# Expert stage of a sequence model on one core: gates kept by expert in DRAM and broadcast back, the next group prepared earlier, wide products issued as column halves

**Profile.** One profiled execution on the slowest core, in us unless ns is written; L12 is line 12 of the kernel. 1 busy time (PEld: TensorE's weight loads), 2 busy tenths in 40 slices (PEclk: granted clock), 3 DMA queues, 4 the chain that ended last, 5 costly groups with the idle time before them and its releaser, 6 DMA issues. The chain is left out here.

```text
span 1444.1 us, 34415 instructions
## 1 busy us (share of the span) xinstructions
PE 1219.1 (84%) x12899; PEld 813.3 (56%) x12899; DVE 976.2 (68%) x1822; ACT 891.0 (62%) x1534; POOL 566.4 (39%) x612
## 2 busy tenths in 40 slices
PE   0141379977499999999999999998999999999998
PEld 0041364455277777777777777785444444444443
DVE  0179658954566667677777767665777778778774
ACT  2010016721277777777777777775777778777775
POOL 5778117941102222222222221112555655655653
PEclk9999989988699999999999999998999999999999
DMA  4721130012000000000000000000000000000000
GB/s 52 126 62 21 30 118 1 0 46 62 1 2 2 2 0 0 0 0 0 0 0 0 0 0 0 1 2 1 7 7 7 12 6 6 11 6 6 11 6 12
DMA packets 52781, 22.59 MB, mean 16 GB/s; under 512 B 35059, under 2 KB 50841, under 8 KB 52697
## 3 DMA queue, kind: packets, MB, share of 16 engines
q1 hardware_dynamic: 49525, 18.53, 5.8%
q0 software_dynamic: 3200, 3.28, 1.3%
HBM read 18.37 MB, written 3.43 MB: 15 GB/s over the span
## 5 line engine op out<-in xcount | busy, mean ns | idle before, releaser
L1474 ACT ACTIVATE m_G<-m_PH,B1S,SC 128x400 f32<-128x400 f32 x512 | 309.6, 690 | 69.8 <-PE m_PH L1517 69.8
L1060 ACT ACTIVATE a_AT<-a_PS,SC 100x800 f32<-100x800 f32 x256 | 237.4, 928 | 49.3 <-PE a_PS L1107 44.9
L888 DVE TENSOR_TENSOR a_TS<-a_PTT,a_TS 64x400 f16<-64x400 f32 x256 | 146.4, 572 | 87.0 <-ACT a_TS L1039 83.1
L1107 PE MATMUL a_PS<-a_TS,a_H 128*64 128x200 f16 (+1 forms) x2048 | 200.0, 250 | 0.0
L1107 PE MATMUL a_PS<-a_TS,a_L 128*64 128x200 f16 (+1 forms) x2048 | 199.9, 250 | 0.0
L1195 PE MATMUL a_PO<-a_AT,a_U 100*64 100x200 f32 x2048 | 196.3, 332 | 0.0
L1532 PE MATMUL m_PY<-m_G,W2S 128*64 128x400 f32 x1024 | 194.6, 502 | 0.0
L1516 PE MATMUL m_PH<-m_H,W1S 128*128 128x400 f16 x512 | 172.5, 337 | 0.0
L1436 POOL TENSOR_TENSOR m_ACC<-m_ACC,m_YW 128x400 f32<-128x400 f32 x112 | 116.7, 1042 | 141.8 <-DVE m_YW L1375 141.8
L1517 PE MATMUL m_PH<-m_L,W1S 128*128 128x400 f16 x512 | 171.8, 335 | 0.0
L1039 ACT CAST a_TS<-a_PTT 64x400 f16<-64x400 f32 x256 | 123.9, 484 | 65.1 <-PE a_PTT L1107 61.9
(11 more groups left out here) (227 smaller groups left out, 2308.4 us busy)
## 6 DMA issues: line engine op xcount, KB each, us to landing
T<-kernels_dram SPq DMA_DIRECT2D x32, 312.5 KB
out_dram<-m_OUT SPq DMA_DIRECT2D x16, 200.0 KB
Z<-in_L_tok_item_emb_dram,IDX POOLq DMA_INDIRECT x100, 3.4
W1N<-in_L_ffn_W_dram SPq DMA_DIRECT2D x2, 512.0 KB
POS<-in_L_tok_pos_emb_dram SPq DMA_DIRECT2D x2, 350.0 KB
W1R<-in_L_ffn_W_dram SPq DMA_DIRECT2D x1, 512.0 KB
W2S<-in_L_ffn_W_dram SPq DMA_DIRECT2D x1, 512.0 KB
D1Z<-in_L_tok_d_w_dram SPq DMA_DIRECT2D x2, 128.0 KB
```

The source lines that it names most:

```text
L888: nc.vector.tensor_tensor(ts[other, h % 2, :], PTT[own, 0:NC], ts[own, h % 2, :], ALU.subtract).then_inc(sem("a_tlow"), 1)
L1060: nc.scalar.activation(AT[k][:], PS[k % 2][0:S, :, 0:NC], ACT.Tanh, scale=SC[0:S, 0:1]).then_inc(sem("a_tanh"), 1)
L1107: last = nc.tensor.matmul(out[lo:hi], w[:, lo:hi], x, **flags)
L1474: nc.scalar.activation(G[e % 2][:, k, c, :], PH[i][:, 0:NC], ACT.Gelu, bias=B1S[:, e, c:c + 1], scale=SC[:, 2:3]).then_inc(sem("m_gelu"), 1)
```

**Starting point.**

- time, median of 3 (lowest to highest): 1443.17 us (1442.78 to 1443.34)
- the profiled execution's own time, its span: 1445.95 us, 1444.1 us
- busy in the span: PE, DVE, ACT, POOL: 1219.1, 976.2, 891.0, 566.4 us
- granted TensorE clock, share of full speed, mean: 0.977
- expert stage: first gelu, last output transposes: 993.76 us, 1439.47 us
- gelu, 512 of 128 partitions by 400: 690 ns each by the page
- transfers of the whole span: 52781 packets, 22.59 MB

**Task.**

```python
def _L0_ffn_ref(x, Wr, br, ln_g, ln_b, W1, b1, W2, b2):      # x: layernorm(h), E=8 experts, D=64, H=256
    xt = x.reshape(N, D)
    logits = xt @ Wr + br
    probs = jax.nn.softmax(logits, axis=-1)
    top_p, top_idx = jax.lax.top_k(probs, 2)
    weights = top_p / top_p.sum(axis=-1, keepdims=True)
    mu = xt.mean(axis=-1, keepdims=True)
    var = ((xt - mu) ** 2).mean(axis=-1, keepdims=True)
    xn = (xt - mu) * jax.lax.rsqrt(var + LN_EPS)
    xe = xn[None, :, :] * ln_g[:, None, :] + ln_b[:, None, :]
    h = jax.nn.gelu(jnp.einsum('end,edh->enh', xe, W1) + b1[:, None, :], approximate=False)
    y = jnp.einsum('enh,ehd->end', h, W2) + b2[:, None, :]
    y_tok = jnp.transpose(y, (1, 0, 2))
    sel = jnp.take_along_axis(y_tok, top_idx[:, :, None], axis=1)
    return (weights[:, :, None] * sel).sum(axis=1)
...
    h = h + _L0_ffn_ref(_layernorm(h, axis=-1), ...)
```

**Patch.**

- The gates of a group are stored to a DRAM scratch, ordered by expert (four stores of two experts each, 4-byte elements), and read back broadcast over 64 partitions, twice for each pair of experts. The transposes of the gates, ScalarE's copy of them, the selector product, its PSUM bank and VectorE's copy out of PSUM go away.
- The free bank makes the expert output `PY` double; `down` waits for the multiplication of two experts back instead of one.
- The preparation of the next group (`scale`, `transpose_in`, `high`, `low`, `logits`, `route`) stands three experts earlier in each engine's order, and centring and squares belong to the group after next.
- `up`, `logits` and both transposes become pairs of products with at most 64 weight columns each; the transposes become products with the identity.

```diff
@@ -773,16 +771,22 @@
                     nc.scalar.copy(EH2[b][:, i, :], PT[i][:, 0:NC]).then_inc(sem("m_h2"), 1)
             return square, high
 
+        def column_halves(out, w, x, m, **flags):
+
+            for lo in range(0, m, HID):
+                hi = min(lo + HID, m)
+                last = nc.tensor.matmul(out[lo:hi], w[:, lo:hi], x, **flags)
+            return last
+
         def expert_norm_tensor(pe, PT):
             def transpose_in(g, b):
                 pe.wait_ge(sem("m_norm"), g + 1)
-                if not first(g):
-                    pe.wait_ge(sem("m_wt"), g)
-                if not isinstance(g, int) or g >= 2:
-                    pe.wait_ge(sem("m_out"), g - 1)
+                if not isinstance(g, int) or g >= 3:
+                    pe.wait_ge(sem("m_out"), g - 2)
                 for t in range(GT):
-                    last = nc.tensor.transpose(PT[t // 4][:, (t % 4) * S:(t % 4 + 1) * S],
-                                               EXN[b][:, t, :, :], EYE[0:S, 0:S])
+                    last = column_halves(PT[t // 4][:, (t % 4) * S:(t % 4 + 1) * S],
+                                         EXN[b][:, t, :, :].rearrange("s d h -> s (d h)"), EYE[0:S, 0:S], P,
+                                         start=True, stop=True)
                 last.then_inc(sem("m_xt"), 1)
             return transpose_in
...
@@ -1273,45 +1277,75 @@
...
-            WG = sb(st, "m_WG", [S, GT, EXPERTS])
-            WP = sb(st, "m_WP", [S, GT, P], F16)
-            EYE16 = sb(st, "m_EYE16", [S, S], F16)
-            WT = two("m_WT", [P, 2, NC], F16)
+            WG = sb(st, "m_WG", [S, EXPERTS * GT])
             G = two("m_G", [P, 2, 2, NC])
-            WBS = two("m_WBS", [P, NC])
+            WBS = sb(st, "m_WBS", [P, EXPERTS, NC])
             YW = two("m_YW", [P, NC])
...
             PT = [pb(st, f"m_PT{i}", [P, 512]) for i in range(2)]
-            PL = PT[0]
+            PL = PT[1]
             PH = [pb(st, f"m_PH{i}", [P, 512]) for i in range(4)]
-            PY = pb(st, "m_PY", [P, 512])
-            PW = pb(st, "m_PW", [P, 512])
-            PW16 = PT[1][:, 0:NC].bitcast(F16)
+            PY = [pb(st, f"m_PY{i}", [P, 512]) for i in range(2)]
...
-                for g in range(GROUPS):
+                def store(g):
                     sp.wait_ge(sem("m_out"), g + 1)
...
+
+                def gates(g):
+                    flat = turn_dram[g].rearrange("s h -> (s h)")
+                    by_token = flat.rearrange("(n s) -> s n", s=S)
+                    by_expert = flat.rearrange("(e k c) -> e k c", e=EXPERTS, k=2)
+                    sp.wait_ge(sem("m_wg"), g + 1)
+                    with nc.allow_non_contiguous_dma(reason="gates by expert"):
+                        for j in range(EXPERTS // 2):
+                            pair = slice(2 * j * GT, (2 * j + 2) * GT)
+                            sp.dma_start(by_token[:, pair], WG[:, pair]).then_inc(sem(f"m_gates_stored{j}"), 16)
+                    for j in range(EXPERTS // 2):
+                        pair = slice(2 * j, 2 * j + 2)
+                        if g > 0:
+                            sp.wait_ge(sem("m_yw"), EXPERTS * (g - 1) + 2 * j + 2)
+                        sp.wait_ge(sem(f"m_gates_stored{j}"), 16 * (g + 1))
+                        for k in range(2):
+                            sp.dma_start(WBS[k * HID:(k + 1) * HID, pair, :],
+                                         by_expert[pair, k, :].partition_broadcast(HID)
+                                         ).then_inc(sem(f"m_gates_loaded{j}"), 16)
+
+                for g in range(GROUPS):
+                    if g >= 2:
+                        store(g - 2)
+                    gates(g)
...
@@ -1357,22 +1391,19 @@
...
-                        link(v.tensor_tensor(WG[:], OH1[:], OH2[:], ALU.add))
                         if not first(g):
-                            dve.wait_ge(sem("m_wt_ps"), g)
-                        link(v.tensor_copy(WP[:, :, 0:EXPERTS], WG[:]))
-                        v.tensor_tensor(WP[:, :, HID:HID + EXPERTS], WG[:], WP[:, :, 0:EXPERTS],
-                                        ALU.subtract).then_inc(sem("m_wp"), 1)
-
-                def weigh(n, e):
-
-                    dve.wait_ge(sem("m_w"), n + 1)
-                    nc.vector.tensor_copy(WBS[e % 2][:], PW[:, 0:NC]).then_inc(sem("m_wbs"), 1)
-                    dve.wait_ge(sem("m_wbs"), n + 1)
+                            for j in range(EXPERTS // 2):
+                                dve.wait_ge(sem(f"m_gates_stored{j}"), g * 16)
+                        v.tensor_tensor(WG[:].rearrange("s (e t) -> s t e", t=GT), OH1[:], OH2[:],
+                                        ALU.add).then_inc(sem("m_wg"), 1)
+
+                def weigh(n, e, g):
+
+                    dve.wait_ge(sem(f"m_gates_loaded{e // 2}"), (g + 1) * 32)
                     dve.wait_ge(sem("m_y"), n + 1)
                     if late(n):
                         dve.wait_ge(sem("m_acc"), n - 1)
-                    nc.vector.scalar_tensor_tensor(YW[e % 2][:], PY[:, 0:NC], B2S[:, e:e + 1], WBS[e % 2][:],
+                    nc.vector.scalar_tensor_tensor(YW[e % 2][:], PY[e % 2][:, 0:NC], B2S[:, e:e + 1], WBS[:, e, :],
                                                    ALU.add, ALU.mult).then_inc(sem("m_yw"), 1)
...
@@ -1400,27 +1432,27 @@
...
                         if exists(nxt):
-                            if e == 2:
-                                squares(nxt, nb)
-                            if e == 3:
+                            if e == 0:
                                 scale(nxt, nb)
-                            if e == 4:
+                            if e == 1:
                                 low(nxt, nb)
+                        if exists(g + 2) and e == 7:
+                            squares(g + 2, b)
                         if e > 0:
-                            weigh(n - 1, e - 1)
+                            weigh(n - 1, e - 1, g)
                         elif exists(g - 1):
-                            weigh(n - 1, EXPERTS - 1)
-                        if exists(nxt) and e == 0:
-                            centre(nxt, nb)
-                        if exists(nxt) and e in (4, 5, 7):
-                            route(nxt, nb, (4, 5, 7).index(e))
-                pipelined(dve, GROUPS, 2, [(begin, 0), (main, 1)])
-                weigh(GROUPS * EXPERTS - 1, EXPERTS - 1)
+                            weigh(n - 1, EXPERTS - 1, g - 1)
+                        if exists(g + 2) and e == 5:
+                            centre(g + 2, b)
+                        if exists(nxt) and e in (1, 2, 4):
+                            route(nxt, nb, (1, 2, 4).index(e))
+                in_order(dve, begin, main)
+                weigh(GROUPS * EXPERTS - 1, EXPERTS - 1, GROUPS - 1)
...
@@ -1435,35 +1467,31 @@
...
                         if exists(nxt):
-                            if e == 2:
-                                rstd(nxt, nb)
+                            if e == 0:
+                                logit_scale(nxt, nb)
                             if e == 3:
-                                logit_scale(nxt, nb)
-                            if e == 6:
                                 exponent(nxt, nb)
+                        if exists(g + 2) and e == 7:
+                            rstd(g + 2, b)
                         if e > 0:
                             accumulate(n - 1, e - 1, b)
                         elif exists(g - 1):
                             accumulate(n - 1, EXPERTS - 1, nb)
-                pipelined(pool, GROUPS, 2, [(begin, 0), (main, 1)])
+                in_order(pool, begin, main)
...
@@ -1474,18 +1502,17 @@
...
                 def main(g, b):
-                    nxt, nb = g + 1, 1 - b
                     for e in range(EXPERTS):
                         gelu(g * EXPERTS + e, e)
-                        if e == 0:
-                            weights(g, b)
-                        if exists(nxt):
-                            if e == 1:
-                                square(nxt, nb)
-                            if e == 3:
-                                high(nxt, nb)
-                pipelined(act, GROUPS, 2, [(main, 1)])
+                        if exists(g + 1) and e == 0:
+                            high(g + 1, 1 - b)
+                        if exists(g + 2) and e == 6:
+                            square(g + 2, b)
+                in_order(act, begin, main)
...
@@ -1495,53 +1522,38 @@
...
-                        o = PL[0:S, t * EXPERTS:(t + 1) * EXPERTS]
-                        nc.tensor.matmul(o, EH2[b][:, t // 4, cols], WRS[:], start=True, stop=False)
-                        last = nc.tensor.matmul(o, EL2[b][:, t // 4, cols], WRS[:], start=False, stop=True)
+                        o = PL[:, t * EXPERTS:(t + 1) * EXPERTS]
+                        column_halves(o, EH2[b][:, t // 4, cols], WRS[:], S, start=True, stop=False)
```

(135 more changed lines are left out.)

**Estimate beforehand.** TensorE was taken to bound the expert stage; 3.2 us saved a group plus about 0.5 from gate transposes, less 1.2 to 1.4, nets 2.3 to 2.6, or 37 to 42 over 16 groups: 1403 us, range 1389 to 1420.

**After the run.** Run time went up by 15.3%.

The changed kernel takes 1665.86 us, the kernel before 1442.97 us in the same comparison: 1.1535 times as long, 95% interval 1.1522 to 1.1549. The forecast was 1403 us. The loss of 223 us lies in the expert stage: GpSimd's first addition of the first group starts at 1030.30 us instead of 1006.84, and the fifteen groups behind it take 40.7 us each instead of 27.3.

A forecast was written before the change was run, and what follows sets the result against it.

The forecast's parts named there:

- what its slots cost: TensorE, one expert: eight `up` products 1.35 us, gap 0.10, selector product 0.19, `down` with the way back 1.44.
- an expert would fall from 3.09 to 2.69 us: TensorE, expert stage: selector slot 0.19 and two gaps of 0.10 go; 21.5 us a group instead of 24.7.
- The price of the transposes as float32 products: TensorE, each group: input transposes need 1.3 us instead of 0.74, output transposes some 0.4 more than now.
- up to 0.4 more was feared: TensorE, each group: twice as many logit products cost up to 0.4 us more.
- A period of about 24.8 us: Expert stage: new time per group, with ScalarE and VectorE staying below it; 37 to 42 us saved over 16 groups.
- "A few tenths" for VectorE's bursts: Expert stage: VectorE's bursts may cost a few tenths of a us although VectorE stays below the new period.
- no gain but no loss either: Start of the expert stage: no gain expected, since the first gates now wait for DRAM.
- The gates' way over DRAM: Each group's 6400 four-byte elements: stores some 7 us, perhaps 12 with latencies and reads, against about as long available.
- The forecast's rival: Gate stores: four-byte writes cost three times these reads, loop over 29 us a group, about 1475 us; slower side 0.08.

**Why the prediction was wrong.**

The main cause of the measured outcome: the gates are stored to DRAM in 6400 packets of 4 bytes a group. They occupy the DMA queue for about 19 us (1203 to 1222 in one group, at 3 GB/s), the reads stand behind them, and the gates' way from VectorE over DRAM back to their first use takes 29.5 us. Since routing for the next group stands behind the first use of the gates in VectorE's order, this way and the 11.1 us up to the next ready gates add up to a circle of 40.6 us a group, where the kernel without transfers needs under 26. With the same bytes stored in runs of 64 bytes, and every wait kept, the kernel took 1417.06 us instead of 1665.86: 249 us less, which is more than the whole loss of 223.

- That TensorE bounds the stage before, and what its slots cost: right. It was busy for 27.16 of 27.27 us of a group.
- That an expert would fall from 3.09 to 2.69 us, because halves side by side cost no more than a whole product and the gaps around the 64-column products vanish: right. Measured 2.70 us (1200.22 to 1202.92 in the changed kernel) wherever TensorE did not wait; with whole products again, and no transfers, the gaps of 0.10 us were back and an expert took 2.96. The Trainium skill states in TensorEngine Tiling (Array Packing), Key Properties, that changing the tiling mode, not just the tile, drains TensorE. The traces agree: the two changes of an expert cost 0.26 us.
- The price of the transposes as float32 products, 1.3 us for the input and 0.4 more than now for the output: right within 0.13 us. Measured 1.43 (0.74 before) and 0.87 (0.48 before); the logits took 0.43 us, less than the 0.8 before, where up to 0.4 more was feared.
- A period of about 24.8 us if the gates arrive in time, and 37 to 42 us saved: off by 0.8 us a group. With no transfers it was 25.6 us, and the kernel took 1419.31 us, 24.9 us less than the 1444.21 of the kernel before beside it. The term that was missed is TensorE's wait of 1.1 to 1.3 us for the scaled tokens: sums of squares, inverse root on GpSimd behind an addition of 1.04 us, and 2.05 us of scaling reach from 1205.61 to 1211.30 of that run, while TensorE was ready for the transposes at about 1210.1. "A few tenths" for VectorE's bursts was too little; the cheaper logits hid part of the miss, since TensorE's work alone came to 24.2 us. That another place of the scaling would take the wait away was not tried. Another 5.9 us went at the start of the stage (first addition at 1012.75 us instead of 1006.84), where the forecast had no gain but no loss either.
- The gates' way over DRAM, some 7 us of stores and 12 in all: this is the step that failed. The stores were priced by a gather of 4-byte elements from DRAM to SBUF, about 10000 packets in 12 us; while it ran it made 1466 packets per microsecond. The stores of 4-byte elements to DRAM ran at 358 per microsecond. They took 19 us and not 7, and from their end to the first use it took some 9 us more, where 5 had been left for the latencies and the reads: 29.5 us and not 12. The other side of the comparison was right: with 64-byte runs 13.4 us lay between ready gates and their first use, about the 12 of the forecast. The Trainium skill's DMA: Bandwidth & Descriptors, Rules for kernel authors, says that a strided last dimension becomes one descriptor per element and should be made contiguous. The packet counts agree: the whole program made 174122 packets, and 78123 with the stores in runs of 64 bytes, 6000 fewer a group.
- The forecast's rival, writes three times as dear as these reads and then a circle of routing and gates of over 29 us a group, 1475 us: it named the mechanism, and the slower side got a chance of 0.08. Its size was too small as well: 29.5 us is what the way alone takes, and the routing comes on top.

Two parts of the loss can be told apart. With all transfers but nobody waiting for the reads the kernel took 1526.12 us, so 107 us over the kernel without transfers (1419.31) are the pace of the queue and the wait before the gates' buffer is overwritten; 140 us more are latency that VectorE waits out. The order in the queue is part of that latency: with two of the four stores behind the first reads it took 1572.24 us. The amount read hardly is: half the reads gave 1651.94 us. What keeps the first reads some 9 us after scattered stores stays open; in the first four of them the DMA engines were busy for 0.39 of the time and moved 29 GB/s, so they were not full. Not tried either is the other half of the circle, routing ahead of the first use of the gates: the logits' products were made by 1215.4 us in the group where VectorE began to read them at 1232.4.

The change without its transfers is a small gain made of two parts of opposite sign: with whole products it took 1455.28 us, 0.8% more than before, so the earlier order, the removed selector and the float32 transposes together lose 12 us, and the halves win 36. Of the 12, 7.4 lie before the first addition of the stage (1014.21 us against 1006.84).

**What to carry to other kernels.**

When data goes over DRAM inside a loop, count its packets and not its bytes, price them by a row of the same direction, and add the whole way (stores, all that stands ahead of the read in the queue, arrival) to the work that is queued behind the first use: if that sum is over the period, it is the period. Storing by single elements cost this kernel 249 us against runs of 64 bytes: store in runs, and look for another place for the stride; which place is cheap, no run here shows. Where 64-column and 128-column products alternate, pairs of 64-column halves took out the gaps here at no cost in stream time (four hidden blocks in 1.35 us either way).

**What the runs showed of the hardware.**

- 4-byte elements: 1466 packets per microsecond from DRAM to SBUF, 358 from SBUF to DRAM, both by SyncE's queue and over 100 partitions, each in one stretch of one trace.
- The same 200 KB broadcast reads landed in a median of 3.9 us behind stores of 64-byte runs and of 10.9 us behind the 4-byte stores; issuing one store of 6.2 KB kept SyncE for up to 8.5 us.
- In the 12 us without work the granted clock fell from 1.00 to 0.50, the lower of the two levels (1.2 of 2.4 GHz), and the next `down` took 2.93 us instead of 1.51. Columns of the line: stretch, length, PE, PEld, DVE, ACT, POOL, clock, DMA share, GB/s.

```profile
1226.00:1228.00 2.00, 0.00 (x0) 0.00 (x0) 0.00 (x0) 0.00 (x0) 0.00 (x0) 0.50 0.51 106
```

  It cost nothing here: the following `up` began at 1235.37, and VectorE, busy with its own routing, came to that `down`'s output only at 1238.62.
